# Attention with six-term split scores: the parts of q and k travel through a memory scratch with zero halves, in 12 transfers a chunk for 18, with new orders on all engines

**Profile.** How to read it: one execution, slowest core, us unless ns; L and a number is a source line. 1 busy time by engine, 2 the same in 40 slices (tenths; PEclk the granted TensorE clock), 3 DMA queues, 4 the chain that set the end, 5 groups by cost and what they waited for, 6 DMA issues and landing times.

```text
span 649.2 us, 17137 instructions
## 1 busy us (share of the span) xinstructions
PE 472.5 (73%) x6832; PEld 340.3 (52%) x6832; DVE 343.8 (53%) x1083; ACT 303.9 (47%) x559; POOL 313.5 (48%) x412
## 2 busy tenths in 40 slices
PE   0445595959688787869696969696978886779552
PEld 0223473747475656565565657564747564637221
DVE  7263152646557474736474746574655545554331
ACT  0111313463728282836465554656382827263541
POOL 2464260837364646455464647372736444304132
PEclk9999957686958586867778686868685957565555
DMA  3365745444553536354544544455454243100000
GB/s 92 93 102 82 112 71 74 73 78 86 65 81 64 84 72 87 70 72 76 63 86 78 85 78 85 79 86 77 70 65 79 49 59 57 14 19 3 17 16 16
DMA packets 60489, 44.05 MB, mean 68 GB/s; under 512 B 5899, under 2 KB 60155, under 8 KB 60411
## 3 DMA queue, kind: packets, MB, share of 16 engines
q1 hardware_dynamic: 60411, 42.97, 40.5%
HBM read 12.49 MB, written 4.26 MB: 26 GB/s over the span
## 4 chain that ended last, share of the span: by engine, by line
PE 43%; SPq 20%; DMA 16%; issue 8%; DVE 6%; POOL 4%; ACT 2%; DVEq 0%; POOLq 0%; ACTq 0%
SPq L330 17%; DMA k_s<-k_p 15%; PE o_ps L468 12%; PE s_ps L437 9%; PE b_ps L512 4%; PE y_ps L486 4%; PE y_ps L479 3%; PE t_ps L454 2%; SPq L336 2%; PE t_ps L528 2%; DVE k_s L788 2%; DVE row_max L898 1%; ACT maxT L637 1%; PE t_ps L538 1%; DVE max_p L906 1%
## 5 line engine op out<-in xcount | busy, mean ns | idle before, releaser
L898 DVE TENSOR_REDUCE row_max<-s_ps 128x8 f32<-128x512 f32 x128 | 86.2, 689 | 110.2 <-PE s_ps L437 109.3
L605 ACT ACTIVATE probs<-t_ps 128x512 f32<-128x512 f32 x128 | 74.0, 596 | 129.1 <-PE t_ps L454 127.5
L437 PE MATMUL s_ps<-k_s,q_s 99*64 99x128 bf16 x1024 | 66.3, 279 | 67.7 <-DMA k_s<-k_p 66.2
L468 PE MATMUL o_ps<-v_s,probs 128*64 128x18 f32 x2048 | 108.7, 259 | 0.0
L468 PEld LDWEIGHTS o_ps<-v_s,probs 128*64 128x64 f32 x2048 | 104.0, 206 | 5.7 <-issue 5.7
L437 PEld LDWEIGHTS s_ps<-k_s,q_s 99*64 99x64 bf16 x1024 | 44.2, 142 | 93.3 <-DMA k_s<-k_p 68.9
L656 ACT ACTIVATE hqT<-y_ps 128x512 bf16<-128x512 int16 x64 | 38.1, 596 | 76.9 <-PE y_ps L479 76.9
L454 PE MATMUL t_ps<-q_s,k_s 105*64 105x64 bf16 x2048 | 57.9, 218 | 16.6 <-ACT probs L605 9.5
L1017 DVE SCALAR_TENSOR_TENSOR y_t<-y_ps,hs,x_b 128x128 f32<-128x128 f32 x64 | 22.3, 349 | 89.2 <-PE y_ps L486 89.2
L706 POOL TENSOR_TENSOR hs<-hs,minus_half 128x4 f32<-128x4 f32 x16 | 16.2, 1015 | 105.0 <-DVE hs L996 105.0
L454 PEld LDWEIGHTS t_ps<-q_s,k_s 105*64 105x64 bf16 x2048 | 50.1, 132 | 26.1 <-ACT probs L605 11.4
(11 more groups left out here) (136 smaller groups left out, 856.1 us busy)
## 6 DMA issues: line engine op xcount, KB each, us to landing
q_s<-q_p SPq DMA_DIRECT2D x96, 128.0 KB
k_s<-k_p SPq DMA_DIRECT2D x192, 64.0 KB
x_t<-in_x SPq DMA_DIRECT2D x16, 256.0 KB, 3.0
ctx_t<-in_ctx SPq DMA_DIRECT2D x16, 256.0 KB, 5.8
out<-y_t SPq DMA_DIRECT2D x16, 256.0 KB, 2.4
keep<-mask_rows_d SPq DMA_DIRECT2D x16, 128.0 KB, 5.3
k_s<-mask_rows_d SPq DMA_DIRECT2D x16, 48.0 KB
q_s<-maxT SPq DMA_DIRECT2D x16, 48.0 KB
```

What stands on the lines that cost most here:

```text
L437: last = nc.tensor.matmul(s_ps[f][b * S:(b + 1) * S, n, :, :], q_s[c % SPREADS][0:MAX_ROW, hp, at], k_s[c % SPREADS][0:MAX_ROW, :, hp, at] ...
L468: last = nc.tensor.matmul(o_ps[b * S:(b + 1) * S, at:at + VW], probs[j % 2][:, b, hp, :], v_s[c % 2][:, 2 * j + b, hp, :], start=True, sto ...
L605: nc.scalar.activation(probs[(u // 2) % 2][:, u % 2, :, :], t_ps[u % 2][:, :, :], ACT.Exp)\
L898: nc.vector.tensor_reduce(row_max[:, j, :, heads].rearrange("p i n -> p n i"), s_ps[f][:, :, :, :], AX.X, ALU.max).then_inc(s_maxed, 1)
```

**Old kernel.**

- median of 3 runs: 650.66 us (647.85 to 655.5)
- the profiled execution, its span: 651.02 us, 649.2 us
- mean granted TensorE clock: 0.738 of full speed
- busy: TensorE, VectorE, ScalarE, GpSimd: 472.5, 343.8, 303.9, 313.5 us
- TensorE idle before the `s_ps` matmuls (L437): 67.7 us, of which 66.2 behind the transfers k_s<-k_p
- chain that ended last: TensorE, issues on SyncE, DMA: 43%, 20%, 16% of the span
- x normalised on GpSimd (L712): 64 instructions of 812 ns
- DMA: 44.05 MB in 60489 packets, nearly all between 512 B and 2 KB

**Task.**

```python
D_K = D_MODEL // H                       # 8
query = q @ w_q.T + b_q                  # q = layernorm(x)
key_p = k @ w_k.T + b_k                  # k = v = ctx_1024
value = v @ w_v.T + b_v
scores = jnp.einsum('bhqd,bhkd->bhqk', query, key_p) / jnp.sqrt(D_K)
scores = jnp.where(mask == 0, NEG_INF, scores)
attn = jax.nn.softmax(scores, axis=-1)
x = jnp.einsum('bhqk,bhkd->bhqd', attn, value)
return x @ w_o.T + b_o
...
def bitlinear(x, w, b):
    xn = rmsnorm(x)
    xq = activation_quant(xn)            # 8 bits, one scale for each token
    wq = weight_quant(w)                 # -1, 0, 1 with one scale
    return jnp.einsum('bsi,oi->bso', xq, wq) + b
h = jax.nn.gelu(bitlinear(x, w1, b1), approximate=False)
return bitlinear(h, w2, b2)
...
x = x + jnp.tanh(g_xattn[0]) * attention(_layernorm(x), ctx_1024, mask)
x = x + jnp.tanh(g_ffn[0]) * ffn(_layernorm(x))
```

**Change tried.** The parts of q and k each have two tiles. They are first written to a scratch in memory (`send_q` one transfer, `send_k` two), laid out by row of the score tile, and read back from there: three transfers for q, where one reads the rows of three, two or one parts, and six for k, which bring both head halves with their zeros (written once in the setup). Scores wait for q and for k on semaphores of their own. x is normalised on VectorE and the tokens are centred on GpSimd, in exchange; `x1` has two tiles, `v_s` three, `x_t` eight; setup tiles share room with later ones. Every engine has a new order of stages, with offsets of its own.

```diff
-SPREAD_DMAS = 3 * len(TERMS) + 1
+Q_DMAS = 3
+K_DMAS = len(TERMS) + 1
 SPREADS = 3
-X_SLOTS = 6
+X_SLOTS = 8
+V_SLOTS = 3
...
+        q_d = [nc.dram_tensor(f"q{i}_d", [3 * TERM_ROWS, HP * TOK], BF16, kind="Internal").ap() for i in range(2)]
+        k_d = [nc.dram_tensor(f"k{i}_d", [3, 2, TERM_ROWS, HP * TOK], BF16, kind="Internal").ap() for i in range(2)]
...
-        q_p = sb("q_p", [P, 3, TOK], BF16)
-        k_p = sb("k_p", [P, 3, TOK], BF16)
+        q_p = [sb(f"q_p{i}", [P, 3, TOK], BF16) for i in range(2)]
+        k_p = [sb(f"k_p{i}", [P, 3, TOK], BF16) for i in range(2)]
         q_s = [sb(f"q_s{i}", [P, HP, TOK], BF16) for i in range(SPREADS)]
         k_s = [sb(f"k_s{i}", [P, 2, HP, TOK], BF16) for i in range(SPREADS)]
-        v_s = [sb(f"v_s{i}", [P, BATCHES, HP, VW]) for i in range(2)]
+        v_s = [sb(f"v_s{i}", [P, BATCHES, HP, VW]) for i in range(V_SLOTS)]
...
-        x1 = sb("x1", [P, PAIRS, P])
+        x1 = [sb(f"x1{i}", [P, PAIRS, P]) for i in range(2)]
...
-            for i in range(-4, CH + 3):
+        def pace(step):
+
+            for i in range(-9, CH + 3):
                 step(i)
-                if setup and i in setup:
-                    setup[i]()
...
-                  .then_inc(spread_in[c % SPREADS], 16)
+                  .then_inc(k_in[c % SPREADS], 16)
+
+            def send_q(c):
+                if c == 0:
+                    out_bias_rows()
+                    bias_rows()
+                after(sp, q_split, c, 1, 1)
+                after_slot(sp, q_in, c - 2, 16 * Q_DMAS)
+                sp.dma_start(q_d[c % 2].rearrange("(n r) (h t) -> (r h) n t", n=3, t=TOK), q_p[c % 2][:, :, :])\
+                  .then_inc(q_out_in[c % 2], 16)
 
             def spread_q(c):
-
-                done = spread_in[c % SPREADS]
-                after(sp, q_split, c, 1, 1)
-                for n, (part, _) in enumerate(TERMS):
+                after_slot(sp, q_out_in, c, 16)
+                after(sp, t_done, c - SPREADS, BATCHES, BATCHES)
+                for n, parts in ((0, 3), (3, 2), (5, 1)):
                     row = TERM_ROWS * n
-                    sp.dma_start(q_s[c % SPREADS][row:row + TERM_ROWS, :, :], q_p[:, part, :]).then_inc(done, 16)
+                    sp.dma_start(q_s[c % SPREADS][row:row + TERM_ROWS * parts, :, :].rearrange("r h t -> r (h t)"),
+                                 q_d[c % 2][0:TERM_ROWS * parts, :]).then_inc(q_in[c % SPREADS], 16)
+
+            def send_k(c):
+                if c == 0:
+                    sp.wait_ge(zeros_set, 2 * 2 * 3 * 16)
+                after(sp, k_split, c, 1, 1)
+                after_slot(sp, k_in, c - 2, 16 * K_DMAS)
+                for i in range(2):
+                    sp.dma_start(k_d[c % 2][:, i, i * DK:(i + 1) * DK, :].rearrange("n d (h t) -> (d h) n t", t=TOK),
+                                 k_p[c % 2][i * S:(i + 1) * S, :, :]).then_inc(k_out_in[c % 2], 16)
 
             def spread_k(c):
-                done = spread_in[c % SPREADS]
-                after(sp, k_split, c, 1, 1)
+                after_slot(sp, k_out_in, c, 32)
                 for n, (_, part) in enumerate(TERMS):
-                    for i in range(2):
-                        row = TERM_ROWS * n + DK * i
-                        sp.dma_start(k_s[c % SPREADS][row:row + DK, i, :, :],
-                                     k_p[i * S:(i + 1) * S, part, :]).then_inc(done, 16)
+                    row = TERM_ROWS * n
+                    sp.dma_start(k_s[c % SPREADS][row:row + TERM_ROWS, :, :, :].rearrange("r i h t -> r i (h t)"),
+                                 k_d[c % 2][part].rearrange("i r f -> r i f")).then_inc(k_in[c % SPREADS], 16)
 
             def maxima(c):
...
+                zeros = k_s[0][0:DK, 0, :, :].rearrange("r h t -> r (h t)")
+                for at in range(2):
+                    for n in range(3):
+                        for i in range(2):
+                            sp.dma_start(k_d[at][n, i, (1 - i) * DK:(2 - i) * DK, :], zeros).then_inc(zeros_set, 16)
...
-                order = ((store, older), (load_x, far), (maxima, now), (spread_k, nxt), (load_ctx, later),
-                         (mask_rows, later), (spread_q, new))
-                for stage, c in order:
+                order = ((load_x, 5), (send_q, 3), (mask_rows, 4), (store, -2), (send_k, 3), (spread_q, 3),
+                         (maxima, 2), (spread_k, 3), (load_ctx, 5))
...
-                    after_slot(pe, spread_in, c, 16 * SPREAD_DMAS)
+                    if c == 0:
+                        ternary_weights()
+                    after_slot(pe, q_in, c, 16 * Q_DMAS)
+                    after_slot(pe, k_in, c, 16 * K_DMAS)
...
-                order = ((ctx_transposes, new), (scores, now, 0), (scores, now, 1), (project_v, new),
-                         (scores, now, 2), (hidden_T, old, 0), (scores, now, 3), (values, now, 0), (down, old, 0),
-                         (scores, now, 4), (scores, now, 5), (hidden_T, old, 1), (scores_max, nxt, 0, 0),
-                         (values, now, 1), (down, old, 1), (scores_max, nxt, 0, 1), (scores_max, nxt, 1, 0),
-                         (scores, now, 6), (scores, now, 7), (hidden_T, old, 2), (values, now, 2), (down, old, 2),
-                         (values, now, 3), (hidden_T, old, 3), (project_k, new), (down, old, 3),
-                         (scores_max, nxt, 1, 1), (in_transposes, mid), (scores_max, nxt, 2, 0),
-                         (att_transposes, now), (scores_max, nxt, 2, 1), (hidden, mid, 0), (scores_max, nxt, 3, 0),
-                         (hidden, mid, 1), (scores_max, nxt, 3, 1), (project_out, now), (hidden, mid, 2),
-                         (max_transposes, nxt), (hidden, mid, 3), (x_transposes, later), (project_q, later))
-                for stage, c, *part in order:
+                order = ((scores_max, 0, 2, 1), (hidden_T, -3, 3), (values, -1, 3), (down, -3, 3),
+                         (scores_max, 0, 3, 0), (in_transposes, -2), (scores_max, 0, 3, 1), (att_transposes, -1),
+                         (hidden, -2, 0), (hidden, -2, 1), (project_out, -1), (max_transposes, 0), (hidden, -2, 2),
+                         (hidden, -2, 3), (x_transposes, 2), (project_q, 2), (ctx_transposes, 2), (scores, 0, 0),
+                         (scores, 0, 1), (project_k, 2), (project_v, 2), (scores, 0, 2), (values, 0, 0),
+                         (hidden_T, -2, 0), (scores, 0, 3), (scores, 0, 4), (down, -2, 0), (scores_max, 1, 0, 0),
+                         (scores_max, 1, 0, 1), (values, 0, 1), (hidden_T, -2, 1), (scores, 0, 5), (scores, 0, 6),
+                         (scores_max, 1, 1, 0), (down, -2, 1), (scores_max, 1, 1, 1), (scores, 0, 7),
+                         (hidden_T, -2, 2), (values, 0, 2), (down, -2, 2), (scores_max, 1, 2, 0))
...
-                order = ((squares, old, 1), (x_out, new), (squares, old, 2), (squares, old, 3), (q_out, new),
-                         (ctx_out, new), (exponentials, now, 0), (exponentials, now, 1), (exponentials, now, 2),
-                         (hidden_T, old, 0), (exponentials, now, 3), (exponentials, now, 4), (hidden_T, old, 1),
-                         (exponentials, now, 5), (exponentials, now, 6), (hidden_T, old, 2), (exponentials, now, 7),
-                         (hidden_T, old, 3), (v_out, new), (in_out, mid), (att_out, now), (gelu, mid, 0),
-                         (gelu, mid, 1), (squares, mid, 0), (gelu, mid, 2), (max_out, nxt), (gelu, mid, 3))
-                for stage, c, *part in order:
+                order = ((ctx_out, 1), (q_out, 1), (exponentials, -1, 0), (exponentials, -1, 1),
+                         (exponentials, -1, 2), (hidden_T, -3, 0), (exponentials, -1, 3), (exponentials, -1, 4),
+                         (v_out, 1), (hidden_T, -3, 1), (exponentials, -1, 5), (exponentials, -1, 6),
+                         (hidden_T, -3, 2), (exponentials, -1, 7), (hidden_T, -3, 3), (in_out, -2), (att_out, -1),
+                         (gelu, -2, 0), (gelu, -2, 1), (max_out, 0), (gelu, -2, 2), (gelu, -2, 3), (squares, -2, 0),
+                         (x_out, 2), (squares, -2, 1), (squares, -2, 2), (squares, -2, 3))
...
-            def normalise(c):
-                after(pool, ln1_rstd, c, 1, 1)
-                after(pool, x_T, c, 1, 0)
-                for j in range(PAIRS):
-                    nc.gpsimd.tensor_scalar(xn[:, j, :], x_t[c % X_SLOTS][:, j, :], mv1[c % 2][:, j, 0:1],
-                                            rstd1[:, j:j + 1], ALU.subtract, ALU.mult).then_inc(xn_ready, 1)
-
-            def parts_of(src, part, ready, c, sent, done):
-
-                after(pool, ready, c, 1, 1)
-                after_slot(pool, spread_in, c - 1, 16 * SPREAD_DMAS)
+            def parts_of(src, part, c, sent, done):
...
             def q_parts(c):
-                parts_of(q_f[:, :], q_p, q_ready, c, 0, q_split)
+                after(pool, q_ready, c, 1, 1)
+                after(pool, k_split, c, 1, 0)
```

(138 more changed lines are left out.)

21 lines of the change are left out of this document (7 added, 14 removed).

**Estimate beforehand.** TensorE, the fullest engine, was taken not to set the pace alone: it waits each chunk for k transfers issued behind the maxima. 651 - 55 (issues saved) + 14 (other waits, clock) + 6 (setup) = 616 us, 8 in 10 between 584 and 655.

**Effect.** Change in run time: +11.8%.

The kernel after the change takes 729.69 us (median of 4, 722.42 to 731.63) against 653.08 us (median of 4): ratio 1.118, 95% interval 1.105 to 1.131. It is slower.

A forecast was written before the change was run, and what follows sets the result against it.

The forecast's parts named there:

- the price of the transfers: k's and the parts' extra bytes: about 2.7 to 4.3 MB a chunk, under 30 of 35 us estimated since rows are 8 KB.
- six issues saved: Chain from maxima to the last k transfer: six issues for twelve, 3.9 us off each chunk, 55 us over some 14.
- The slow end that the prediction named: k transfers need 10.9 us behind their issues, others queue; chain unchanged or 1 us longer, 668 us; slower by over 1%: 0.20.
- 14 us deduction: About a quarter of the 55 us gain lost to waits coming up behind and to TensorE's clock, averaging 0.74.
- The setup: Before the chunks: twelve zero transfers and a round trip add about 6 us.

**Why the prediction was wrong.**

**Main cause.** Through the scratch, k goes into the score tile with its zero halves, 1.57 MB a chunk for 0.79, in transfers that each write 16 neighbouring rows, and these transfers are slow: 14.1 us a chunk from the first issue to the last packet. Behind them TensorE stands ahead of the first row-maxima scores, 5.3 us a chunk on average, and then mostly works at half its clock up to the next maxima. With the same bytes in the same 8 KB rows, but the rows of each transfer (q's too) laid 6 apart, the k transfers took 8.6 us and the kernel 584.27 us for 729.69; with q merely in as many transfers, rows left neighbouring, it stayed at 729.42 us. With the zeros left out, in 12 transfers of 8 neighbouring rows, it took 582.97 us.

**The step that failed is the price of the transfers.** The sum took 3.9 us off each chunk for six issues saved and added nothing for the doubled bytes of k: it let the 6.99 us that the last transfer needed behind its issue stand, and held 144 GB/s, the rate of the busiest slices before, for a low estimate because the rows grew to 8 KB. 13.0 us passed behind the last issue in the chunk read. The rate over the k transfers was 111 GB/s, and 183 GB/s with the rows 6 apart. In slices of 1 us or less it was mostly 115 to 131 GB/s and mostly 199 to 279 GB/s. The Trainium skill (SBUF — State Buffer, section "Door 1: The DMA port swizzle") says that the rate depends on how many of 16 ports the partitions of a transfer reach, and gives 4 ports and 104 GB/s for a 1 MiB transfer into partitions 0 to 15. The trace's rate is close to that, and the effect of spacing agrees. The traces do not show the ports, and the kernel with 12 transfers of 8 neighbouring rows did as well (582.97 us) as the one with rows apart, which that rule alone would not give.

**The six issues saved were real, and beside the point.** Six k issues took 3.0 us where twelve had taken 7.8. But the way from one chunk's maxima to the next scores grew from 14.3 to 17.7 us on average, and the way from these scores to the next maxima from 19.8 to 20.9 us. With the twelve issues kept under the new orders, the first of the two was 12.9 us: the new orders took most of the wait away without saving an issue.

**The slow end that the prediction named came nearest, with the wrong reason and the wrong price.** It had long rows no faster than short ones, k 10.9 us behind its issues, and 668 us in all. Slow k transfers did lengthen the chain. But the same long rows were fast when laid apart, and the price left out the clock. The granted clock in steps of 2 us (columns: stretch, its length, TensorE busy with its matmuls, clock as a share of full speed, busy share of the DMA engines, which can pass 1 in so short a stretch, GB/s), before the change and after it:

```profile
314.00:316.00 2.00, 0.12 (x3) 0.93 1.07 131
316.00:318.00 2.00, 0.00 (x0) 0.50 1.04 89
...
330.00:332.00 2.00, 2.00 (x14) 0.50 0.70 78
332.00:334.00 2.00, 2.00 (x29) 0.80 0.53 138
334.00:336.00 2.00, 2.00 (x25) 1.00 0.44 124
```

```profile
317.00:319.00 2.00, 0.54 (x14) 1.00 0.87 98
319.00:321.00 2.00, 0.00 (x0) 0.59 0.92 89
321.00:323.00 2.00, 0.55 (x12) 0.50 1.21 261
...
333.00:335.00 2.00, 2.00 (x34) 0.50 0.27 61
...
343.00:345.00 2.00, 2.00 (x8) 0.50 0.00 0
```

In both, TensorE stands for about 5 us and the clock falls to 0.50, that is 1.2 GHz, while it stands. Before the change it is back at 1.00 some 14 us after the stand; in the new order it is still 0.50 when the next maxima go out. So the way from the first scores to the maxima took 21.8 us here, against 14.0 us in a chunk with the rows apart and no stand; on average it was 20.9 against 16.9 us. Over the run TensorE was busy 524.3 us with neighbouring rows and 451.4 us with rows apart. These 73 us are the same work done slower, and lie beside the 142 us between the two spans; how much of them the end hung on is not shown. When 24 matmuls a chunk were put into the wait, with the transfers left as they were, the kernel took 682.48 us, 47 less than after the change. That confirms that the clock is part of the loss. The Trainium skill (TensorE: Matmul & The Clock Gate, Part 1) has the slow level as the default which activity releases. The fall during the stand agrees with it; the 18 us of unbroken work at 0.50 behind the stand do not follow from it.

A stand before these scores is not all that lowers the clock. With the rows apart, the stand there was 0.8 us a chunk on average, and still the clock was near half (0.50 to 0.58) from the scores to the maxima in seven of 15 chunks, for 13 of 15 after the change; with the k transfers issued ahead of the maxima, TensorE stood 9 to 14 us at another place in most chunks, and the clock was full on this way in 13 of 15. What tips it stays open.

**A fuller engine did not pay with its clock.** The prediction took part of a 14 us deduction for that. With the old transfers under the new orders TensorE was busy 76% of the span at a mean clock of 0.747; after the change it was 72% at 0.618, and before 73% at 0.738.

**The gain was there, and larger than predicted.** The new orders, the doubled part tiles and the exchange of work between VectorE and GpSimd, with the 18 old transfers, took 582.95 us, some 75 us below before; the prediction hoped for 35 in all. Which of the three brings it was not tried. The scratch with its zeros then added 147 us.

**The setup** was put at 6 us and is 11.0 (first maxima at 79.1 us for 68.1). Issuing the k transfers ahead of the maxima was no way out: 711.44 us, with a wait of 12.9 us for the maxima in the chunk read.

**What to carry to other kernels.**

Count a transfer by where it lands as well as by its bytes, row length and number: here the same bytes went into 16 neighbouring partitions at 111 GB/s and into spread ones at 183 GB/s, and since a contraction's rows can be in any order the spacing was free. Zeros that already stand in the tile were not worth sending to save issues. A stand of TensorE can cost more than its length if the clock falls in it: the same stretch of work took 13.3 us at the full clock and 21.1 us at half, so price what follows at both levels.

**What the runs showed that was not expected.**

- In five of 15 chunks after the change TensorE stood in the middle of a group of matmuls that waits for nothing in the code, 6.6 to 8.2 us. Each time a 16 KB packet of the queue "instruction" started only 0.7 to 1.9 us after the last k packet and ended 1.3 to 1.5 us before TensorE went on, and the first scores came 4.2 to 6.6 us after the last k packet, for 1.0 to 1.6 us in the other ten. So, as it seems, TensorE then stood for its own instructions, held up by the same slow transfers. Before the change there is no such stand of over 1.5 us in any but the last chunks.
- After a stand of 4.85 us TensorE was busy without a break for 18 us (327 to 345) and the granted clock stayed 0.50; before the change, with other work in the same place, it rose after about 14 us.
- A kernel with more standing can hold a higher mean clock: with the k transfers ahead of the maxima TensorE was busy 59% of the time at 0.769.
- The 75 us that the orders and tiles brought were wholly hidden: with 147 us of new cost on top, only the kernel with the old transfers under the new orders shows that both exist.
